# Blocks 0 and 3 of a four-block network: stacked queries, keys and maxima through memory

### What does this kernel compute?

```python
# per block: x = x + attention(xn) + feed_forward(xn), xn the normalized x
# block 0
attn = jnp.einsum('bhqd,bhkd->bhqk', q, k) / jnp.sqrt(jnp.float32(D))
attn = attn + alibi                      # a slope per head times the key's position
attn = jnp.where(causal, attn, jnp.finfo(jnp.float32).min)
p = jax.nn.softmax(attn, axis=-1)
o = jnp.einsum('bhqk,bhkd->bhqd', p, v).transpose(0, 2, 1, 3).reshape(B, T, C)
return o @ Wo + bo
# block 3, no mask
q = rope(q)    # halves of 8 channels: t1 * cos - t2 * sin, t1 * sin + t2 * cos
k = rope(k)
scores = jnp.einsum('bgqtd,bgsd->bgqts', q, k) / math.sqrt(QDIM)
attn = jax.nn.softmax(scores, axis=-1)
```

### What was edited?

Queries and keys are made with channels in the partitions ("qk", the weights now stationary). ScalarE writes the high part from PSUM with the bias ("q_high"; in block 3 first "biased", then "rope" on DVE over whole 1024-element rows), DVE the low part ("q_low"). The sync queue stores three copies (high, low, high, or high, high, low) to a buffer in memory in which the parts of a head lie one below the other ("keep"), and a GpSimd queue loads the stack of a group from there ("bring"), into one of three slots. The maxima are turned by a DVE transpose in blocks of 32, stored to memory and loaded into a row of the query stack ("max_keep", "max_bring"). The constant rows are written to memory once. "cut", "cut_pool", "fold", "folded", "refold", "refolded", "biased" on DVE, "rope_a", "rope_b" and "rope_cos" are gone. The masks of block 0 stay products. The contraction of scores is 64 rows long instead of 50 and 52. All engines have a new order (DUE), and PSUM banks are given out anew; the values have products of their own ("vals"). The columns of wqk3 are laid out by halves.

```diff
+        to = bank("qk", k, b, i)
         pe.wait_ge(*at("cut_low", k, b))
         pe.wait_ge(*at("split_high", k // 3))
+        for mc in range(KC):
+            cols = slice(i * C + mc * P, i * C + (mc + 1) * P)
+            pairs = [pair for kc in range(KC) for pair in three([w[:, kc, cols] for w in (m.wqk_high[k], m.wqk_low[k])], [x[:, kc, :] for x in (m.high(k, b), m.cut_low)])]
+            made = products(to[:, mc, :], pairs)
+        made.then_inc(*s.done("qk"))
...
         to = bank("score", k, b, g, p, qt)
-        pe.wait_ge(*at("folded", k, b, g, 0))
-        pe.wait_ge(*at("folded", k, b, g, 1))
-        n = (qt + 1) * P if k == 0 else T
+        pe.wait_ge(*s.brought(k, b, g))
+        n, slot = (qt + 1) * P if k == 0 else T, s.slot(b, g)
         for hh in PAIRS:
             r0 = hh * STACK
-            made = mm(to[:, hh, 0:n], m.qs[g % 2][r0:r0 + AUG + 2, p, qt * P:(qt + 1) * P], m.ks[g % 2][r0:r0 + AUG + 2, p, 0:n], start=True, stop=k == 3)
+            made = mm(to[:, hh, 0:n], m.qs[k][slot][r0:r0 + STACK, p, qt * P:(qt + 1) * P], m.ks[k][slot][r0:r0 + STACK, p, 0:n], start=True, stop=k == 3)
         if k == 0:
...
-    def refold(k, b, g):
-
     def prob(k, b, g, kt, p):
         to = bank("prob", k, b, g, kt, p)
-        pe.wait_ge(*at("refolded", k, b, g))
-        q0 = kt * P if k == 0 else 0
+        pe.wait_ge(*s.max_brought(k, b, g))
+        q0, slot = kt * P if k == 0 else 0, s.slot(b, g)
         for hh in PAIRS:
             r0 = hh * STACK
-            made = mm(to[:, hh, q0:T], m.ks[g % 2][r0:r0 + AUG + 4, p, kt * P:(kt + 1) * P], m.qs[g % 2][r0:r0 + AUG + 4, p, q0:T], start=True, stop=k == 3)
...
+    def rope(b, i):
+        raw, to = m.raw, m.turned_raw[i]
+        dve.wait_ge(*at("biased", b, i))
+            dve.wait_ge(*s.kept(3, b - 1, i))
+        over_both = lambda table: table[:, :].unsqueeze(1).to_broadcast([P, KC, T])
+        V.tensor_tensor(to[:, :, :], raw[:, :, :], over_both(m.cos), ALU.mult).then_inc(*dve.up())
+        dve.wait_ge(*dve.own())
+        V.tensor_tensor(raw[:, :, :], raw[:, :, :], over_both(m.sin), ALU.mult).then_inc(*dve.up())
+        dve.wait_ge(*dve.own())
+        V.tensor_tensor(to[:, 0, :], to[:, 0, :], raw[:, 1, :], ALU.subtract).then_inc(*dve.up())
+        V.tensor_tensor(to[:, 1, :], raw[:, 0, :], to[:, 1, :], ALU.add).then_inc(*s.done("rope"))
+
+    def q_low(k, b, i):
+        dve.wait_ge(*at("q_high", k, b, i))
+        low_, high_ = m.q_low[k][i], m.q_high[i]
+        if k == 0:
+            to = bank("qk", k, b, i)
+            if b > 0:
+                dve.wait_ge(*s.kept(k, b - 1, i))
+            for mc in range(KC):
+                V.scalar_tensor_tensor(low_[:, mc, :], to[:, mc, :], m.bias_qk[k][:, KC * i + mc:KC * i + mc + 1], high_[:, mc, :].bitcast(F32),
+                                       ALU.add, ALU.subtract).then_inc(*(s.done("q_low") if mc else dve.up()))
+        else:
+            V.tensor_tensor(low_[:, :, :], m.turned_raw[i][:, :, :], high_[:, :, :].bitcast(F32), ALU.subtract).then_inc(*s.done("q_low"))
...
-    def cut(k, b, g):
-        V.tensor_copy(stack[:, :, :, :, 0:D], raw).then_inc(*dve.up())
-        dve.wait_ge(*dve.own())
-        V.tensor_tensor(stack[:, :, 0, :, D:2 * D], raw[:, :, 0], stack[:, :, 0, :, 0:D].bitcast(F32), ALU.subtract).then_inc(*dve.up())
-        V.tensor_tensor(stack[:, :, 1, :, 2 * D:3 * D], raw[:, :, 1], stack[:, :, 1, :, 0:D].bitcast(F32), ALU.subtract).then_inc(*s.done("cut"))
...
         dve.wait_ge(*s.last("top", [(k, b, g, p, qt) for p in PAIRS for qt in range(TT)]))
-        V.tensor_scalar(cols[:, :, :, 0], top_, -1.0, None, ALU.mult).then_inc(*dve.up())
-        dve.wait_ge(*dve.own())
-        V.scalar_tensor_tensor(cols[:, :, :, 1], top_, -1.0, cols[:, :, :, 0].bitcast(F32), ALU.mult, ALU.subtract).then_inc(*s.done("shift"))
+        dve.wait_ge(*dve.own())
+        V.scalar_tensor_tensor(cols[:, :, 1], top_, -1.0, cols[:, :, 0].bitcast(F32), ALU.mult, ALU.subtract).then_inc(*dve.up())
+        dve.wait_ge(*dve.own())
+        V.transpose(m.max_rows[k][g % 2][:, :].bitcast(F32), m.minus_max[k][g % 2][:, :].bitcast(F32)).then_inc(*s.done("shift"))
...
-    def folded(k, b, g, half_):
-        to, cols = bank("fold", k, b, g, half_), (m.ks if half_ else m.qs)[g % 2]
-        act.wait_ge(*at("fold", k, b, g, half_))
-        A.copy(cols[:, :, :], to[:, :, :]).then_inc(*s.done("folded"))
-    def refolded(k, b, g):
-        to = bank("refold", k, b, g)
-        act.wait_ge(*at("refold", k, b, g))
-        A.copy(m.qs[g % 2][:, :, :], to[:, :, :]).then_inc(*s.done("refolded"))
...
+    def q_high(k, b, i):
+                act.wait_ge(*s.last("unit", [(2, BATCH - 1, j) for j in range(UNITS)]))
+            A.copy(m.q_high[i][:, :, :], m.turned_raw[i][:, :, :]).then_inc(*s.done("q_high"))
+            return
+        act.wait_ge(*s.loaded("bias0"))
+        for mc in range(KC):
+            A.activation(m.q_high[i][:, mc, :], to[:, mc, :], ACT.Identity, bias=m.bias_qk[k][:, KC * i + mc:KC * i + mc + 1]).then_inc(*(s.done("q_high") if mc else act.up()))
...
+    def bring(k, b, g):
+        slot = s.slot(b, g)
+        for i in PAIRS:
+            pool.wait_ge(*s.kept(k, b, i))
+        pool.wait_ge(*s.loaded("extra3" if k == 3 else f"extra{b % 2}"))
+        if G * b + g >= 3:
+            b2, g2 = (b, 0) if g == 3 else (b - 1, g + 1)
+            pool.wait_ge(*s.last("prob", [(k, b2, g2, kt, p) for kt in range(TT) for p in PAIRS]))
+        for i, to in enumerate((m.qs[k][slot], m.ks[k][slot])):
+            Q.dma_start(to[:, :, :], kept[k, b % 2, i].rearrange("(g p r) t -> g r p t", g=G, p=2)[g]).then_inc(*s.bringing(b, g))
+
+    def max_bring(k, b, g):
+
+        pool.wait_ge(*s.max_kept(k, b, g))
+        rows = kept_max[k, b, g].rearrange("(n h c) q -> h c n q", h=4, c=2 * TT)
+        Q.dma_start(m.qs[k][s.slot(b, g)][MAX_ROW:P:P // 4, :, :].rearrange("h p (t n q) -> h (p t) n q", t=TT, q=32), rows).then_inc(*s.max_bringing(b, g))
...
+    def keep(k, b, i):
+
+        sp.wait_ge(*at("q_high", k, b, i))
+        sp.wait_ge(*at("q_low", k, b, i))
+        if b >= 2:
+            for g in range(G):
+                sp.wait_ge(*s.brought(k, b - 2, g))
+        rows = kept[k, b % 2, i].rearrange("(c r j) t -> j r c t" if k == 0 else "(r c j) t -> j r c t", c=KC, j=TERMS)
+        high, low = m.q_high[i], m.q_low[k][i]
+        for j, part in enumerate((high, low, high) if i == 0 else (high, high, low)):
+            send(rows[j], part[:, :, :].bitcast(F32), s.keeping(i))
+
+    def max_keep(k, b, g):
+        sp.wait_ge(*at("shift", k, b, g))
+        send(kept_max[k, b, g], m.max_rows[k][g % 2][:, :].bitcast(F32), s.max_keeping(b, g))
+
     parts = {"load": load, "tern_load": tern_load, "expert_load": expert_load, "fetch": fetch, "store_y": store_y, "spline_load": spline_load,
-             "comb_store": comb_store, "comb_load": comb_load, "store": store, "stored": stored}
...
```

More of the change, by code:

```diff
@@ L104 @@
     "SP": {
-        "load": [(n,) for n in ("ident", "x0", "bias0", "qkv0", "x1", "x2", "x3", "extra0", "wo0", "inbox", "small1", "vec1", "front1", "gates1", "rest1", "centre1",
+        "load": [(n,) for n in ("ident", "x0", "bias0", "qkv0", "x1", "x2", "x3", "extra0", "extra1", "extra3", "wo0", "inbox", "small1", "vec1", "front1", "gates1", "rest1", "centre1",
                                 "qkv2", "small3", "bias3", "qkv3", "wo3", "shared3")],
@@ L108 @@
         "spline_load": keys(range(4)), "comb_store": keys(B), "comb_load": keys(B), "store": keys(B), "stored": [()],
+        "keep": keys(HEADS, B, PAIRS), "max_keep": keys(HEADS, B, range(G)),
     },
@@ L324 @@
-    "rows": "020420400204",
-    "out": "77676676676777676676766676767667",
-    "unit": "2204204002204202022402240202024424422004424024024220242022420442",
-    "down": "76767766",
-    "mean": "7767",
-    "proj": "0024424040242022",
-    "gate": "6776676766677776",
-    "gamma": "4004",
-    "inflow_turn": "0224",
-    "mem_turn": "76776776",
-    "shared": "2004200240204004",
-    "count": "6777",
-    "merge": "76",
-    "expert_turn": "6767767677767677",
-    "expert_in": "2424404202402424",
@@ new lines @@
+    "unit": "0404042444422424400402022404442402244002240242040424040220040202",
+    "down": "76766777",
+    "mean": "6666",
+    "proj": "0402400000242424",
+    "gate": "7667677666776767",
+    "gamma": "2440",
+    "inflow_turn": "2042",
+    "mem_turn": "76666767",
+    "shared": "4202420404444024",
+    "count": "6766",
+    "merge": "76",
+    "expert_turn": "7676777776766766",
+    "expert_in": "0224404204204224",
+    "expert_fold": "6666676676676777",
+    "expert_out": "6777677677676776",
@@ L348 @@
+    "spline": "402002240204",
+    "qk2": "4022",
+    "v2": "76677676",
+    "score2": "7776776776766667",
+    "probs_turn": "6776677667677767",
+    "comb_turn": "7677",
+    "mix": "200404242444202420204000020224244002240242444024",
 }.items()}
@@ L511, in comb_landed, with keeping, kept, slot @@
```

(135 more changed lines are left out.)

202 lines of the change are left out of this document (82 added, 120 removed), and 284 rows, old and new, of the table DUE.

### What does the profiler show before the change?

How to read it: one execution, slowest core, us unless ns; L and a number is a source line. 1 busy time by engine, 2 the same in 40 slices (tenths; PEclk the granted TensorE clock), 3 DMA queues, 4 the chain that set the end, 5 groups by cost and what they waited for, 6 DMA issues and landing times.

```text
span 1338.5 us, 19778 instructions
## 1 busy us (share of the span) xinstructions
PE 1212.3 (91%) x7788; PEld 796.3 (59%) x7804; DVE 938.6 (70%) x1779; ACT 666.7 (50%) x976; POOL 413.8 (31%) x394
## 2 busy tenths in 40 slices
PE   1789999999999989897789999998999899799988
PEld 0567777677655554554358888886346346445544
DVE  8978575776658999852766645389778676877671
ACT  5335565654767777552133323131772564375473
POOL 3655540034002242402562214034313411421310
PEclk9989999998999999999599999998899889999989
DMA  7200000000060000173530000004101000100200
GB/s 214 67 1 1 2 1 2 2 1 1 1 235 17 16 32 8 56 222 123 132 53 1 24 1 1 1 20 98 29 1 48 1 1 1 47 1 1 95 1 17
DMA packets 31581, 52.80 MB, mean 39 GB/s; under 512 B 5280, under 2 KB 19712, under 8 KB 30720
## 3 DMA queue, kind: packets, MB, share of 16 engines
q1 hardware_dynamic: 27408, 40.57, 9.4%
q0 software_dynamic: 4080, 10.97, 3.7%
HBM read 43.57 MB, written 10.52 MB: 40 GB/s over the span
## 4 chain that ended last, share of the span: by engine, by line
PE 59%; DVE 24%; ACT 6%; issue 5%; POOL 3%; DMA 3%; SPq 0%; DVEq 0%; ACTq 0%; POOLq 0%
PE pair L648 17%; PE bank L648 16%; PE bank L736 7%; PE pair L724 5%; PE pair L704 5%; DVE max L1146 3%; PE pair L686 3%; ACT probs L1641 2%; PE pair L715 2%; DMA gathered<-outbox,slots 2%; POOL gathered L2010 1%; PE pair L694 1%; DVE xn L1065 1%; DVE hidden L1196 1%; PE bank L744 1%
## 5 line engine op out<-in xcount | busy, mean ns | idle before, releaser
L1146 DVE TENSOR_REDUCE max<-pair 128x2 f32<-128x1024 f32 (+3 forms) x256 | 254.7, 1021 | 110.6 <-PE pair L694 57.1
L1641 ACT ACTIVATE probs<-pair 128x1024 f32<-128x1024 f32 (+3 forms) x256 | 212.7, 868 | 94.0 <-PE pair L694 53.5
L704 PE MATMUL pair<-ks,qs 50*128 50x512 f32 (+3 forms) x512 | 117.2, 472 | 17.8 <-DVE max L1146 6.4
L1968 POOL TENSOR_TENSOR h_low<-hidden,h_high 128x512 fp32r<-128x512 f32 x64 | 83.4, 1310 | 133.8 <-ACT h_high L1681 133.4
L736 PE MATMUL bank<-probs,v 128*32 128x512 f32 (+3 forms) x1024 | 114.2, 529 | 0.7 <-ACT probs L1641 0.7
L724 PE MATMUL pair<-qs,ks 52*128 52x512 f32 (+3 forms) x512 | 107.7, 442 | 7.8 <-DVE max L1146 2.7
L704 PEld LDWEIGHTS pair<-ks,qs 50*128 50x128 f32 x512 | 50.9, 198 | 76.3 <-DVE max L1146 28.7
L2028 POOL TENSOR_TENSOR h<-mix_h,h 128x512 bf16<-128x512 f32 x48 | 56.0, 1180 | 125.3 <-DVE mix_h L1537 72.0
L724 PEld LDWEIGHTS pair<-qs,ks 52*128 52x128 f32 x512 | 47.9, 187 | 77.5 <-ACT probs L1641 22.3
L1673 ACT ACTIVATE hidden<-pair 128x512 f32<-128x512 f32 x64 | 37.9, 598 | 89.0 <-PE pair L648 79.6
L1196 DVE SCALAR_TENSOR_TENSOR hidden<-hidden,pair 128x512 f32<-128x512 f32 x64 | 43.6, 682 | 48.7 <-ACT hidden L1673 48.6
(11 more groups left out here) (333 smaller groups left out, 2926.9 us busy)
## 6 DMA issues: line engine op xcount, KB each, us to landing
expert_in<-in_experts_in SPq DMA_DIRECT2D x16, 352.0 KB, 4.7
expert_out<-in_experts_out SPq DMA_DIRECT2D x16, 256.0 KB, 5.8
h<-comb SPq DMA_DIRECT2D x4, 1024.0 KB, 5.2
x<-in_x SPq DMA_DIRECT2D x4, 512.0 KB, 6.1
tern_raw<-in_ffn_in SPq DMA_DIRECT2D x8, 256.0 KB, 5.6
inbox<-zeros SPq DMA_DIRECT2D x4, 512.0 KB, 6.5
tokens<-inbox SPq DMA_DIRECT2D x16, 128.0 KB, 2.5
outbox<-expert_y SPq DMA_DIRECT2D x16, 128.0 KB, 4.0
```

The costliest lines, as they stand in the source:

```text
L704: made = mm(to[:, hh, 0:n], m.qs[g % 2][r0:r0 + AUG + 2, p, qt * P:(qt + 1) * P], m.ks[g % 2][r0:r0 + AUG + 2, p, 0:n], start=True, stop=k ...
L1146: V.tensor_reduce(m.max[:, g % 2, qt, 2 * p:2 * p + 2], to[:, :, 0:n], AX.X, ALU.max).then_inc(*s.done("top"))
L1641: A.activation(m.probs[(2 * kt + p) % 4][:, :, q0:T], to[:, :, q0:T], ACT.Exp, scale=0.25).then_inc(*s.done("exp"))
L1968: Q.tensor_tensor(m.h_low[k][:, j, :], m.hidden[k][j % 2][:, :], m.h_high[k][:, j, :].bitcast(F32), ALU.subtract).then_inc(*s.done("low"))
```

### How fast was the old version?

| | before |
|---|---|
| time, median of 3 | 1340.66 us |
| span of the profiled execution | 1338.5 us |
| PE busy | 1212.3 us (91%) |
| DVE busy | 938.6 us (70%) |
| ACT busy | 666.7 us (50%) |
| POOL busy | 413.8 us (31%) |
| DMA moved | 52.80 MB, mean 39 GB/s |
| the longest chain, by engine | PE 59%, DVE 24%, ACT 6%, issue 5%, POOL 3%, DMA 3% |

### What did the forecast say?

The prediction took TensorE to bound block 0's attention, with other waits taking a share in block 3. From 1340.7 us it took 37 us for block 0 and 20 us for block 3, giving 1284 us, range 1258 to 1330.

### Faster or slower?

Faster: a run takes 2.9% less time than it did.

The changed kernel takes 1302.28 us (median of 4, 1298.49 to 1305.89) against 1339.45 us of the kernel before in the same comparison: a ratio of 0.9711, 95% interval 0.9673 to 0.9749, that is 38 us less.

What follows compares the result with a forecast made beforehand.

Steps and rivals of the forecast that it cites:

- TensorE bounds block 0: count the whole 42 us of its turns there, less about 5 us for the first store and load, 37 us.: Block 0's attention: TensorE limits it, so removing its turns gains the whole 42 us less about 5 us at the start.
- Blocks 1 and 2, put at nothing.: Blocks 1 and 2: the forecast sum has no term for them, only 37 us and 20 us for blocks 0 and 3.
- In block 3 count 60% of 42 us, 25 us, less some 5 us at its start.: Block 3: removed turns partly uncover waits on VectorE and the mixture's products, so 25 us gained, less some 5 us.
- None of the other engines should become the new limit.: Block 0: VectorE, ScalarE and GpSimd lose cuts and copies as well, so none should become its limit.
- The transfers are hidden.: Stores and loads of queries and keys: hidden where the order makes queries far enough ahead; the DMA engines were idle.
- The way to slower that was named: Each of 32 groups: maxima's transfers queue behind 512 KB ones, 10 us more, a third uncovered, adding 105 us; slower: 0.12.
- the 15 to 20 us estimated: A sequence's six stores: worth 15 to 20 us if they share the engines, from 6.1 us for one 512 KB transfer.

### Why was the prediction right, and which of its terms were off?

Forecast was 1284 us, faster, with a range of 1258 to 1330 us; measured were 1302.28 us, ratio 0.9711 (0.9673 to 0.9749). The direction and the range held; the gain of 38 us was two thirds of the 56 us forecast.

**The main cause.** The change takes 768 turns of 128x128, 83.5 us, off TensorE, and puts an order beside it that suits the lighter load. With the turns put back in runs, directly ahead of the scores, and all else of the change kept, the kernel took 1.0128 of the time before (1.0078 to 1.0177): their absence is worth 56 us, and everything else of the change together, the transfers and the new order, costs 17 us. The order is part of the cause, though: in the kernel before, in its own order, seven of eight turns left out gave nothing (1.0047, 1.0006 to 1.0087), and there TensorE idled 11.5 us more in block 0 and ran at a granted clock of 0.89 instead of 0.99. And with 50.4 us taken off ScalarE and 20.5 us off VectorE in the old order, all turns kept, the gain was 0.8% (0.992, 0.9891 to 0.995).

**"TensorE bounds block 0: count the whole 42 us of its turns there, less about 5 us for the first store and load, 37 us."** This is the term that was off: block 1 began only 21.8 us sooner, 15 us short. Of these, 8 or 9 us are the price of the turns: with them back in runs, block 1 began 33.3 us later and not 42, so 0.8 of them is on the path. The rest is that 11.5 us were lost beside them (33.3 less 21.8) where 5 were counted. They are not a wait for the first stored and loaded stack: none of TensorE's waits in the first 100 us is for one, and the first score starts at 64.7 us, 8.0 us sooner than before. The first 100 us show other things. TensorE's first product, of the feed-forward part's ternary weights, starts at 14.1 us instead of 9.9. Between 40 and 80 us TensorE is busy for 21.5 us instead of 30.3, at a granted clock of 0.62 instead of 0.96. What each of these costs stays open: 96 filler turns in TensorE's waits changed nothing (0.9688 against 0.9711) and brought the clock of the first 100 us only from 0.78 to 0.81, so they do not say what the clock costs; and doubling the stores, which costs 10 us in all, moved the start of block 1 by 7.1 us, so part of the 11.5 us may be the stores' own time.

**Blocks 1 and 2, put at nothing.** In the new order 9.2 us of block 2's products stand behind block 3's first projections; with these counted to block 2, blocks 1 and 2 took about 7 us more. The largest wait of the changed kernel stands there, 19.9 us for VectorE's spline tables ("cubics"), in the kernel before 7.6; together TensorE waited 22.4 us for them instead of 16.3. Part of what block 0 had gained was spent waiting there. No run changes this place, so the 7 us are read from the trace and not shown by a run.

**"In block 3 count 60% of 42 us, 25 us, less some 5 us at its start."** Right in size: with the turns back block 3 took 25.3 us more, and with block 2's late products counted to block 2 it is about 20 us shorter than before, as counted. The 60% was an estimate without rows behind it that the run bore out. The start holds a delay that can be won back: with the experts' weights loaded from bfloat16 sources of half the bytes, without a cast, the kernel took 0.964 of the time before, 9.5 us less than the changed kernel, and the first score of block 3 started 12.8 us sooner. The delay is not in the chain of projection, rotation, stores and load alone. In the changed kernel the last store ahead of the first stack's load, 512 KB, took 17.3 us to land while the experts' loads were under way, and the load went out 0.5 us after it; with the lighter loads that store took 6.0 us.

The Trainium skill, DMA: Bandwidth & Descriptors, section SWDGE vs HWDGE vs iDMA, says that a cast during a transfer can only be had from GpSimd's queue, and that one such queue is allocated. By that the casting loads and the stack's loads share one queue. The traces do not show the stack's load held up in it: with the lighter loads it went out at 899.93 us, before the experts' second load landed at 906.5, and with doubled stores it went out 4.3 us after that landing.

**"None of the other engines should become the new limit."** Too easy. With 36.5 us of VectorE and 63.2 us of ScalarE work added and no turn, the changed kernel took 1.0322 (1.0268 to 1.0375) of the time before, 82 us more than without. TensorE is still the busiest in block 0, but a score passes VectorE or ScalarE before its PSUM buffer is free, and the run says that there is little slack in that ring. The added work stood inside the ring, so 82 us is not the price of what the change took off these engines.

**"The transfers are hidden."** Right in the main, the late store in block 3 aside: no wait of TensorE is put down to the maxima's transfers (1.4 and 2.4 us, 16 KB) and one of 6.0 us to a stack's load; 24 MB of stores added cost 10 us. The way to slower that was named, small transfers queued behind large ones in each group, did not come about. One sequence's six stores took 24.9 us from the first issue to the last landing at the start of block 3 (888.14 to 913.1 us), more than the 15 to 20 us estimated, with the experts' loads beside them.

### What carries over to other kernels?

Price removed work of the busiest engine by putting it back the way it stood, in the new kernel: here that gave 0.8 of its busy time in a stage at 98% and 0.6 in one at 91%, while taking it out of the old order gave nothing. Follow a gain through the stages behind it: one that arrives early at a wait for another engine is spent there. Count the start of each stage as a chain of its own, and list what other transfers are under way while its first stores and loads run. When a load goes out late, look up when each transfer that it waits for had landed before a queue is blamed, and before two traces are cut at a mark, count the work on either side of it. A hand-made order is part of the kernel: single instructions dropped in between others cost about twice what they cost in a run.

### What did the runs show of the hardware?

- Turns put singly or in pairs among the scores cost TensorE more than turns in runs: 384 of them in block 3 raised its whole busy time by 67.2 us, 175 ns each, while 768 in runs of 8 to 16 raised it by 57.3 us, 75 ns each. By groups of instructions it is 225 ns (86.5 us for 384 in block 0) against 105 to 107 ns. The scores read 64 rows, the turns 128; no run says which of the two, the place or the change of rows, is the reason.
- The granted clock can fall while TensorE shows as busy: 0.91 over 359.5 us with 356.2 us busy when turns stood one or two at a time between the scores, 0.97 over 308.7 us with 301.1 us busy when they stood in runs. The clock's levels are 1.2 and 2.4 GHz, so 0.91 is 18% of that time at the lower one. The Trainium skill, Perfetto Trace Analysis, section Matmul Optimizations, says "it's important that matmuls execute back-to-back in batches"; these two stretches agree.
- A transfer's time to landing depends on what moves beside it: a 512 KB store took 17.3 us while the experts' loads (1536 and 768 KB as they land, cast from float32) were under way, 6.0 us beside the same loads from bfloat16 sources, and 3.9 to 4.6 us in the median of the whole kernel.
- Loads on GpSimd's queue were issued while earlier ones of that queue were still under way: at 899.93 us, with the experts' second load landing at 906.5.
- Four normalizations on VectorE took 9.69 us together, where the median of one is 407 ns, while GpSimd issued loads and ran elementwise work without a pause. No run isolates this, so the cause is not shown. VectorE's timeline in the changed kernel:

```profile
107.58 1.18 DVE L1102 TENSOR_TENSOR cut_low<-pair,cut_high 128x1024 fp32r<-128x1024 f32 x1
108.68 9.69 DVE L1088 TENSOR_SCALAR xn<-x,moments,rstd 128x256 f32<-128x256 f32 x4
```
